# A mixed pair in layer 2, a fourth buffer for GpSimd's pairs, later top weights, and other orders in the first two chunks

## What was changed

Pair 5 of layer 2 turns from W to P, with its first tile still whole and its second split. The ring of P gets a fourth buffer; VectorE waits for TensorE before it overwrites a buffer of which TensorE reads a tile whole. The tail is used in another order. The large top weights and the dense inputs are loaded near the end into the space of the shifted copies. At the start, the first ids are loaded with their base in one transfer, layer 0 of chunk 0 goes tile by tile, two more rehearsal matmuls keep TensorE at work, and chunk 1 has its own order of use. GpSimd's gathers and two of ScalarE's steps change their places.

```diff
-KIND = {1: "PDWPPDWP", 2: "DPDWPWDW"}
+KIND = {1: "PDWPPDWP", 2: "DPDWPPDW"}
+MIXED = {1: [], 2: [5]}
-TAIL_USE = [5, 7, 6]
+TAIL_USE = [7, 5, 6]
-WARM_UP, KEEP_WARM = 6, 2
+SECOND_USE = [2, 0, 1, 3, 6, 4, 5, 7]
+WARM_UP, KEEP_WARM = 6, 4
-RING = {"W": 4, "P": 3, "D": 2}
+RING = {"W": 4, "P": 4, "D": 2}
+def split_part(layer, g):
+    return slice(1, PAIR) if layer != 0 and g in MIXED[layer] else slice(0, PAIR)
...
 # SyncE
-            sp.dma_start(ids_sb[:, :], ids).then_inc(ids_loaded, 16)
+            sp.dma_start(based_ids[:, 0:FIRST_IDS], ids[:, 0:FIRST_IDS]).then_inc(first_ids_loaded, 16)
...
-                block_free(0)
                 store_rows(c, s, sp)
...
-            for dst, src in top:
+            for dst, src in ((bt1_sb, bt1), (bt2_sb, bt2), (wt3_sb, wt3)):
...
+            tiles_free(CHUNKS - 2, 2)
+            sp.dma_start(dense_sb, ...)
+            sp.dma_start(wt1d_sb, ...)
+            sp.dma_start(wt1_sb, ...)
+            tiles_free(CHUNKS - 1, 4)
+            sp.dma_start(wt2_sb, wt2.rearrange("(t p) n -> p t n", p=128)).then_inc(wt2_loaded, 16)
 # GpSimd
-                nc.gpsimd.tensor_tensor(plow[k][:, :, :], pfull[:, k, :, :], phigh[k][:, :, :],
+                t = split_part(layer, g)
+                nc.gpsimd.tensor_tensor(plow[k][:, t, :], pfull[:, k, t, :], phigh[k][:, t, :],
                                         ALU.subtract).then_inc(low["P"], 1)
...
-                fed = 2 if begins else 1
-                gather_two(begun, fed - begun)
+                fed = 2 if begins else 0
+                gather_two(begun, fed - begun if begins else 0)
                 take_low(1, c, s, 4)
                 take_low(1, c, s, 7)
+                take_low(2, c - 1, s - 1, 5)
                 gather_two(fed, 3)
 # ScalarE
+                t = split_part(layer, g)
-                nc.scalar.copy((phigh if kind == "P" else dhigh)[k][:, :, :], full
+                nc.scalar.copy((phigh if kind == "P" else dhigh)[k][:, t, :], full
...
                     take_high(1, c, s, 7)
...
+                    take_high(2, c - 1, s - 1, 5)
                     take_high(2, c - 1, s - 1, 6)
 # VectorE
-                    wait(dve, low["P"], n - PRING + 1)
+                    wait(dve, (used if read_whole(c, layer, g) else low)["P"], n - PRING + 1)
...
             def layer0_first(g):
-                dve.wait_ge(first_picked, FIRST_PICKED[g])
-                nc.vector.tensor_tensor(whole[slot(0, 0, 0, g)][:, :, :], FIRST_TILES[g], twice(xall[0][:, :]),
-                                        ALU.mult).then_inc(made["W"], 1)
+                for t in range(PAIR):
+                    dve.wait_ge(first_picked, FIRST_PICKED[g, t])
+                    nc.vector.tensor_tensor(whole[slot(0, 0, 0, g)][:, t, :], FIRST_TILES[g][:, t, :],
+                                            xall[0][:, :], ALU.mult
+                                            ).then_inc(first_made if t == 0 else made["W"], 1)
 # TensorE
+                    terms = []
+                    for t in range(PAIR):
+                        tile = g * PAIR + t
+                        if tile in WHOLE_TILES[layer]:
+                            j = WHOLE_TILES[layer].index(tile)
+                            terms += [(ww[layer][:, j, :], full[:, t, :])]
+                        else:
+                            j = SPLIT_TILES[layer].index(tile)
+                            terms += [(wh[layer][:, j, :], zh[k][:, t, :]),
+                                      (wh[layer][:, j, :], zl[k][:, t, :]),
+                                      (wl[layer][:, j, :], zh[k][:, t, :])]
...
-                contract(1, c, s, y1, use[1], first=use[1][0], last=use[1][-1])
+                order = SECOND_USE if isinstance(c, int) and c == 1 else use[1]
+                contract(1, c, s, y1, order, first=order[0], last=order[-1])
```

More of the change, by code:

```diff
@@ L49 @@
 LOADED = 16
-TOP_LOADS = 7
-KIND = {1: "PDWPPDWP", 2: "DPDWPWDW"}
+TOP_LOADS = 6
+KIND = {1: "PDWPPDWP", 2: "DPDWPPDW"}
+MIXED = {1: [], 2: [5]}
 ORDER = {n: {k: [g for g in range(PAIRS) if KIND[n][g] == k] for k in "WPD"} for n in (1, 2)}
-SPLIT = {n: [g for g in range(PAIRS) if KIND[n][g] != "W"] for n in (1, 2)}
+WHOLE_TILES = {n: [g * PAIR + t for g in range(PAIRS) for t in range(PAIR)
+                   if KIND[n][g] == "W" or (g in MIXED[n] and t == 0)] for n in (1, 2)}
+SPLIT_TILES = {n: [k for k in range(TILES) if k not in WHOLE_TILES[n]] for n in (1, 2)}
 TAIL = [5, 6, 7]
@@ L152, in slot, with read_whole @@
     return number(layer, alike, g) % RING[kind_of(layer, g)]
+def split_part(layer, g):
+    return slice(1, PAIR) if layer != 0 and g in MIXED[layer] else slice(0, PAIR)
+def read_whole(c, layer, g):
+    if isinstance(c, int) and c < 2:
+        return True
+    j = TURN["P"].index(("tail" if layer == 2 and g in TAIL else layer, g))
+    part, h = TURN["P"][(j - PRING) % len(TURN["P"])]
+    return part != 0 and h in MIXED[2 if part == "tail" else part]
 def wait(eng, semaphore, count):
@@ L158, in wait, with dlrm_tower @@
         eng.wait_ge(semaphore, count)
-def dlrm_tower(nc, tables, ids, field_base, dense_t, w0a, w0b, w0sq, masks, picks, groups,
+def dlrm_tower(nc, tables, ids, dense_t, w0a, w0b, w0sq, masks, picks, groups,
                w1_whole, w1_split, w2_whole, w2_split,
@@ L180, in dlrm_tower @@
         scratch = nc.dram_tensor("x_scratch", [CHUNKS, ROWS, COLS], fp32, kind="Internal")
-        ids_sb = sb("ids_sb", [128, CHUNKS * PER_GROUP], i32)
-        base_sb = sb("base_sb", [128, 1])
+        based_ids = sb("based_ids", [128, 1 + CHUNKS * PER_GROUP], i32)
+        ids_sb, base_sb = based_ids[:, 1:], based_ids[:, 0:1].bitcast(fp32)
+        FIRST_IDS = 1 + 2 * PER_GROUP
         own_group = sb("own_group", [128, GROUPS], i32)
@@ L214, in dlrm_tower @@
         wsq_high = sb("wsq_high", [128, MAPS], fp32r)
-        ww = {n: sb(f"w{n}_whole", [128, PAIR * len(ORDER[n]["W"]), MAPS]) for n in (1, 2)}
-        wh = {n: sb(f"w{n}_high", [128, PAIR * len(SPLIT[n]), MAPS], fp32r) for n in (1, 2)}
-        wl = {n: sb(f"w{n}_low", [128, PAIR * len(SPLIT[n]), MAPS], fp32r) for n in (1, 2)}
+        ww = {n: sb(f"w{n}_whole", [128, len(WHOLE_TILES[n]), MAPS]) for n in (1, 2)}
+        wh = {n: sb(f"w{n}_high", [128, len(SPLIT_TILES[n]), MAPS], fp32r) for n in (1, 2)}
@@ L219, in dlrm_tower @@
+        wl = {n: sb(f"w{n}_low", [128, len(SPLIT_TILES[n]), MAPS], fp32r) for n in (1, 2)}
         bias = [sb(f"bias{n}_sb", [128, 1]) for n in range(3)]
-        wt1_sb = sb("wt1_sb", [128, 2, HID1])
-        wt1d_sb = sb("wt1d_sb", [PARTS * DENSE, HID1])
-        dense_sb = sb("dense_sb", [PARTS * DENSE, BATCH])
         bt1_sb = sb("bt1_sb", [128, HID1 // 128])
-        wt2_sb = sb("wt2_sb", [128, HID1 // 128, HID2])
         bt2_sb = sb("bt2_sb", [128, HID2 // 128])
         wt3_sb = sb("wt3_sb", [128, HID2 // 128])
-        parts = [nc.alloc_sbuf_tensor_at(f"parts{s}", [128, n, COLS], fp32r, offset=xsh_at[s])
-                 for s, n in enumerate((15, 4))]
+        PARTS_AT = (5, 0)
@@ L231, in spare @@
+        parts = [nc.alloc_sbuf_tensor_at(f"parts{s}", [128, n, COLS], fp32r,
+                                         offset=xsh_at[s] + PARTS_AT[s] * COLS * 4)
+                 for s, n in enumerate((11, 8))]
         def spare(s, first, tiles):
-            return parts[s][:, first:first + tiles, :]
-        wt1_high, wt1_low = spare(0, 0, 2), spare(0, 2, 2)
-        wt2_high, wt2_low = (spare(0, t, 2).rearrange("p t (v j) -> p (t v) j", v=2)
+            return parts[s][:, first - PARTS_AT[s]:first - PARTS_AT[s] + tiles, :]
@@ new lines, in dlrm_tower @@
+        wt1_sb = xsh[0][:, 0:2, :]
+        wt1d_sb = xsh[0][0:PARTS * DENSE, 2, :]
+        dense_sb = xsh[0][0:PARTS * DENSE, 3:5, :].rearrange("p t n -> p (t n)")
+        wt2_sb = xsh[1][:, 8:10, :].rearrange("p t (v j) -> p (t v) j", v=2)
+        dense_parts = spare(0, 5, 2).rearrange("p t n -> p (t n)")[0:PARTS * DENSE, :]
+        wt1d_parts = spare(0, 7, 1)[0:PARTS * DENSE, 0, :]
+        wt1_high, wt1_low = spare(0, 8, 2), spare(0, 10, 2)
+        wt2_high, wt2_low = (spare(1, t, 2).rearrange("p t (v j) -> p (t v) j", v=2)
@@ L236, in dlrm_tower @@
                              for t in (4, 6))
-        dense_parts = spare(0, 8, 2).rearrange("p t n -> p (t n)")[0:PARTS * DENSE, :]
-        wt1d_parts = spare(0, 10, 1)[0:PARTS * DENSE, 0, :]
-        pool_high, pool_low = ([spare(0, t, 2), spare(1, t - 11, 2)] for t in (11, 13))
+        pool_high, pool_low = ([spare(0, t, 2), spare(1, t - 12, 2)] for t in (12, 14))
         hid2 = xsh[1][:, 12:12 + 2 * BLOCKS2, :].rearrange("p (m h) n -> p m (h n)", h=2)
@@ L251, in dlrm_tower @@
         flat = pfull[:, :, :, :].rearrange("p s t n -> p (s t n)")
-        n_split = {n: PAIR * len(SPLIT[n]) * MAPS for n in (1, 2)}
+        n_split = {n: len(SPLIT_TILES[n]) * MAPS for n in (1, 2)}
         wraw = {n: flat[:, (n - 1) * n_split[1]:(n - 1) * n_split[1] + n_split[n]]
```

(96 more changed lines are left out.)

## What the kernel has to compute

```python
# e: 1024 samples x 32 fields x 16, gathered from 32 tables by ids
x0 = h = e
for i in range(3):                                  # three cross layers of 128 maps
    z = (x0[:, :, None, :] * h[:, None, :, :]).reshape(B, F * G, E)
    y = relu(einsum('oc,bce->boe', W[i], z) + b[i])
    if i != 2:
        x_keep, h = y[:, :64], y[:, 64:]
    else:
        x_keep = y
    xs.append(x_keep)
z = sum(concatenate(xs, axis=1), axis=2)            # 256 numbers for each sample
h = concatenate([z, dense_ctx], axis=1)             # 272
h = maximum(h @ W_top1 + b_top1, 0)                 # 512
h = maximum(h @ W_top2 + b_top2, 0)                 # 256
y = h @ W_top3
```

## Baseline

| what | value |
|---|---|
| time, median of 3 runs (lowest to highest) | 948.21 us (947.83 to 948.59) |
| the profiled execution: its own time, its span | 947.88 us, 946.1 us |
| TensorE (PE) busy | 930.8 us, 98% |
| VectorE (DVE) busy | 895.9 us, 95% |
| GpSimd (POOL) busy | 747.5 us, 79% |
| ScalarE (ACT) busy | 590.5 us, 62% |
| chain of waits that ended last | PE 96%, DVE 2%, issue 1%, ACT 1% |

### One profiled run, no edit

The page is one execution under the profiler, slowest core; times in us unless marked ns, Lnnn a source line. Parts: engine busy times, 40 slices in busy tenths (PEclk is TensorE's granted clock), DMA queues, the critical chain, the costliest instruction groups (busy, mean ns, idle before and its releaser), DMA issues.

```text
span 946.1 us, 11776 instructions
## 1 busy us (share of the span) xinstructions
PE 930.8 (98%) x3188; PEld 599.9 (63%) x3188; DVE 895.9 (95%) x829; ACT 590.5 (62%) x710; POOL 747.5 (79%) x513
## 2 busy tenths in 40 slices
PE   6899999999999999999999999999999999999999
PEld 3566666666666666666666666666666666666665
DVE  3899999999999999999999999999999999999981
ACT  3566666666666666666666666666666666666654
POOL 6888888898888889888888988888898888876520
PEclk9999999999999999999999999999999999999999
DMA  6854454355445434544543454455345445434000
GB/s 208 347 210 159 146 197 179 128 180 197 155 149 196 172 135 177 196 147 157 196 173 134 178 196 155 148 196 170 136 178 196 143 161 196 171 130 183 1 1 0
DMA packets 43310, 153.24 MB, mean 162 GB/s; under 512 B 8631, under 2 KB 21815, under 8 KB 26904
## 3 DMA queue, kind: packets, MB, share of 16 engines
q1 hardware_dynamic: 33368, 148.17, 42.0%
q0 software_dynamic: 8192, 2.11, 2.3%
q10 hardware_dynamic: 1728, 2.69, 0.8%
HBM read 148.75 MB, written 4.20 MB: 162 GB/s over the span
## 4 chain that ended last, share of the span: by engine, by line
PE 96%; DVE 2%; issue 1%; ACT 1%; DMA 0%; ACTq 0%; DVEq 0%
PE banks L962 80%; PE banks L972 11%; PE banks L1065 1%; PE banks L986 1%; PE banks L1013 1%; PE banks L978 1%; DVE pfull L779 0%; DMA masks_sb<-in_masks 0%; DVE banks L779 0%; DVE whole L779 0%; PE banks L1073 0%; PE banks L1025 0%; ACT banks L572 0%; PE banks L988 0%; DVE whole L906 0%
## 5 line engine op out<-in xcount | busy, mean ns | idle before, releaser
L460 POOL TENSOR_TENSOR plow<-pfull,phigh 128x1024 fp32r<-128x1024 f32 x192 | 456.2, 2392 | 94.1 <-ACT phigh L594 87.7
L962 PE MATMUL banks<-whole,w_whole 128*128 128x512 f32 x640 | 296.6, 594 | 3.8 <-DVE whole L779 3.7
L449 POOL DMA_INDIRECT gathered<-in_tables,rows_now x256 | 245.6, 959 | 65.3 <-issue 54.4
L594 ACT CAST phigh<-pfull 128x1024 fp32r<-128x1024 f32 x192 | 201.2, 1048 | 96.4 <-DVE pfull L779 94.6
L594 ACT CAST dhigh<-banks 128x1024 fp32r<-128x1024 f32 x160 | 162.3, 1014 | 144.0 <-DVE banks L779 140.5
L779 DVE TENSOR_TENSOR pfull<-xsh,banks 128x1024 f32<-128x1024 f32 x192 | 233.0, 1213 | 4.4 <-ACT banks L572 4.4
L779 DVE TENSOR_TENSOR banks<-xsh,banks 128x1024 f32<-128x1024 f32 x160 | 196.1, 1226 | 6.6 <-ACT banks L572 5.4
L788 DVE TENSOR_TENSOR dlow<-banks,dhigh 128x1024 fp32r<-128x1024 f32 x160 | 195.1, 1220 | 1.1 <-ACT dhigh L594 1.1
L779 DVE TENSOR_TENSOR whole<-xsh,banks 128x1024 f32<-128x1024 f32 x160 | 194.5, 1215 | 0.0
L962 PE MATMUL banks<-phigh,w_high 128*128 128x512 f32 x384 | 190.4, 496 | 0.9 <-POOL plow L460 0.9
L962 PEld LDWEIGHTS banks<-whole,w_whole 128*128 128x128 f32 x640 | 120.8, 189 | 108.9 <-issue 94.9
(11 more groups left out here) (69 smaller groups left out, 633.0 us busy)
## 6 DMA issues: line engine op xcount, KB each, us to landing
xsh<-x_scratch SPq DMA_DIRECT2D x128, 1024.0 KB, 6.0
xall<-x_scratch SPq DMA_DIRECT2D x31, 256.0 KB, 3.0
gathered<-in_tables,rows_now POOLq DMA_INDIRECT x256, 2.8
x_scratch<-gathered SPq DMA_DIRECT2D x32, 128.0 KB, 1.8
wt_sb<-in_wt SPq DMA_DIRECT2D x2, 512.0 KB
pfull<-in_w_split ACTq DMA_DIRECT2D x1, 768.0 KB, 4.8
pfull<-in_w_split ACTq DMA_DIRECT2D x1, 640.0 KB, 5.9
w_whole<-in_w_whole ACTq DMA_DIRECT2D x1, 384.0 KB, 6.7
```

Of the source, the lines that this page charges most:

```text
L449: pool.indirect_dma_start(out=gathered[s][:, n * EMBED:(n + 1) * EMBED], out_offset=None, in_=tables, in_offset=bass.IndirectOffsetOnAxis( ...
L460: nc.gpsimd.tensor_tensor(plow[k][:, :, :], pfull[:, k, :, :], phigh[k][:, :, :], ALU.subtract).then_inc(low["P"], 1)
L594: nc.scalar.copy((phigh if kind == "P" else dhigh)[k][:, :, :], full).then_inc(high[kind], 1)
L962: done = nc.tensor.matmul(y, w, z, start=start and m == 0, stop=stop and m == len(terms) - 1)
```

## A guess before measuring

TensorE was taken to set the time, busy 27.60 of 27.60 us in a mid-run chunk, with VectorE close behind. 948.2 - 4 (split tiles after waits) - 1.5 (start) = 942.7 us, range 939 to 946.5.

## Measured

Change in run time: -0.38%.

| what | before | after |
|---|---|---|
| time, median of 6 runs each (lowest to highest) | 948.02 us (947.04 to 948.59) | 944.20 us (943.76 to 944.44) |
| ratio after/before, 95% interval | | 0.9962 [0.9951, 0.9973] |
| the profiled execution: its time, its span | 947.88 us, 946.1 us | 944.44 us, 942.6 us |
| TensorE, VectorE, GpSimd busy | 98%, 95%, 79% | 98%, 95%, 84% |

The kernel became 3.8 us (0.4%) faster; 942.7 us was forecast, with a range of 939 to 946.5.

What follows compares the result with a forecast made beforehand.

Steps and rivals of the forecast that it cites:

- The gain per tile: TensorE in mid-run: a whole tile costs 0.86 us, a split one 0.70; 0.16 us per chunk, 5 us over 32.
- The step that failed: Mid-run chunks: VectorE's 27.38 us lie just under 27.44, so about a fifth of the gain is lost; 4 us left.
- It fits, barely: GpSimd in mid-run: half a pair more, 1.29 us per 128x512 subtraction, fits into its 1.89 us wait before the last pairs.
- The start: First chunk: rehearsals fill most of 2.23 us idleness, clock loss about 1.6 us, layer 0 half a micro-second earlier; gain 1.5 us.
- The top weights: Loaded later, behind work that is still running; claimed to come at no visible cost.
- The way to slower: GpSimd needs 0.3 us more per chunk than TensorE takes now, and TensorE waits: 958 us; chance of slower 0.09.

## Afterwards

### Why the prediction was right in direction and range, and where it failed

**The main cause.** The kernel got 3.8 us faster mainly since one tile of each chunk went from a whole product, 0.86 us of TensorE, to a split one, 0.70: a chunk in mid-run fell from 27.60 to 27.44 us, 0.165 x 32 = 5.3 us in all. The rest of the change, the new start above all, added 1.95 us; this is what the kernel gained with this pair of tiles left whole, the tail in its old order and all else changed (945.77 against 947.72 us). Some 3.5 us were given back, nearly all of it through GpSimd, which has to subtract one tile (half a pair) more in each chunk: 5.3 + 1.95 - 3.5 = 3.75.

**The gain per tile** was forecast as 0.16 us a chunk, 5 us in all, and was measured as 0.165 and 5.3. The Trainium skill, FP8 and Floating Point Precision, section TensorE Precision Notes, says that a true fp32 product takes four passes through the array. The trace agrees in the main: a whole tile costs 0.86 us, 3.7 times the 0.23 us of one fp32r matmul.

**The step that failed: about a fifth of the gain, 1 us, was to be lost to waits, because VectorE's 27.38 us a chunk lie just under the new 27.44.** About two thirds of the 5.3 us were lost, and to GpSimd. VectorE is busy for 27.38 of the new 27.44 us in mid-run, and TensorE still runs without a gap there; here a nearly full engine cost nothing as long as it was ahead. Of the 3.5 us:

- 2.1 us went in chunks 2 to 4. With the tile split, TensorE needs 57.84 us from layer 0 of chunk 2 to that of chunk 4; with the pair whole it needs 56.07, though each of those chunks should take 0.165 us longer (1.77 + 2 x 0.165). Leaving out four of GpSimd's gathers in each of two early chunks (their rows stay old ones) brought 57.84 down to 55.94 and the time to 941.22 us. GpSimd is the late one there: it waits for no other engine from 61 to 131 us, and between 72 and 131 us TensorE's matmuls wait three times for its low parts, 1.9 us in all.
- 1.4 us went at two stalls of GpSimd in mid-run, 1.00 and 0.99 us long, each of which made one chunk 0.7 us longer. Behind the first, the next result that TensorE needs from GpSimd was 0.86 us late, and without a stall it is ready only 0.31 us ahead. With the pair left whole the same stall made no chunk longer: even behind it this result was ready 1.1 us ahead.

**"It fits, barely"** was said of GpSimd's added work, and is right as an average: 26.57 us of work in a chunk of 27.44, where about 25.4 of 27.60 were needed before. It was wrong as a conclusion. With so little room GpSimd does not wait for a high part again until 133 us, in the chunk after the early losses end. And GpSimd's two waits, 0.87 us together, lie close to each other in the chunk: a stall behind them reaches TensorE, since the next result is ready only 0.31 us ahead. The subtraction of a pair takes GpSimd 2.39 us where VectorE takes 1.22 for the like. The Trainium skill, GPSIMD Engine Reference, section 3.1 on elementwise work, gives 4,497 against 2,293 ns for an fp32 sum of 2,048 elements, a ratio of 1.96; the ratio here is 1.96 too.

**The start** was put at 1.5 us, and was too small. By layer 0 of chunk 2 TensorE was 2.44 us ahead: 0.24 us before layer 0 of chunk 0, 1.02 from there to chunk 1, and 1.18 to chunk 2, which the forecast did not have. With the pair left whole 1.95 us stay. The share of the two further rehearsals is not settled. With them alone taken out, the granted clock over 27 to 54 us fell from 1.00 to 0.94 and chunk 0 took 21.35 in place of 20.29 us, 1.06 us more; but the time stayed where it was, 944.13 against 944.20 us.

**Why the range held.** A gain of about 5 - 1 + 1.5 = 5.5 us was forecast, and 3.75 came. The larger start hid a part of the missed loss, and a range of 7.5 us took in the rest; so the hit is luck as far as the waits go.

**The top weights** at the end cost nothing, as forecast: from layer 0 of chunk 31 to the end it took 946.1 - 875.70 = 70.4 us before and 942.6 - 872.60 = 70.0 us after.

**The way to slower**, GpSimd needing more time in every chunk than TensorE did before, did not come: GpSimd's cycle would have had to exceed 27.60 us, and is 26.57.

**What stays open:** 1.05 us from chunk 2 to 3 that were not removed by any run (27.81 us before, about 28.5 us in all the runs with less on GpSimd), with GpSimd's order and VectorE's full queue both possible; why layer 0 of chunk 0 comes anywhere from 20.81 to 22.12 us in kernels that share their start; and what makes GpSimd stand still for 1 us.

### What to carry to other kernels

Work that is moved from the engine that sets the pace to one with 8% to spare is paid for where that engine has a backlog, at the start, and where it stalls; so ask not only whether the average fits, but how many chunks the remaining room needs to work off a start, and how far ahead of its use each of its results is ready. Follow one record that every chunk has once through both traces: its distances show at once which chunks win and which give back. Here the engine at 99.8% that was ahead cost nothing, and the one at 97% that was behind did.

### What the runs showed of the hardware that was not expected

An engine can stand still for about 1 us with nothing in the profile to explain it. After, GpSimd does so at 389.16 and 774.03 us (1.00 and 0.99 us); before, it was ScalarE at 401.42 and 787.91 us (1.29 and 1.30 us), where no chunk got longer. The two are 384.87 us apart after, which is 14 chunks of 27.44 and the 0.71 lost at the first stall, and 386.49 before, 14 chunks of 27.61; so they go with the program's progress. With two rehearsals they stand at 388.88 and 773.71 us; with the pair left whole at 388.39 and 774.87, and ScalarE has one of 1.30 at 785.79; with four gathers left out early there is one, at 414.08; with one gather fewer in every chunk there is none. No loading of instructions is seen at them: over 230 to 795 us the DMA queues of the kernel after are these two, and the two that load instructions (10 and 13 packets in the whole span) are not among them.

```profile
q1 hardware_dynamic: 20458, 93.92, 44.2%
q0 software_dynamic: 5344, 1.38, 2.6%
```

Which engine stalls differs between these profiles, one of each kernel. Whether it costs depends on how far ahead that engine's next result is.
